# Four-layer graph network: where and when the node tables of the two edge orders are made, and where layer 0's near rows are kept

## The diff under test

The table by destination is made beside the sort: its counts stand between the groups of layer 0's projection on ACT. The table by source is made in groups of four blocks, and each group's rows are scattered as soon as it is ready. The q and k rows of layer 0 stay in SBUF (`near_qk`) instead of being read back for the two spreads. Several buffers move to make room.

```diff
 proj0_sort_act, for each group g of 13:
                 if g < NG - 1:
                     normed0(act, g + 1)
+                if g:
+                    for j in range((g - 1) * BPG, g * BPG if g < NG - 1 else NN):
+                        dst_count_act(act, 0, j)
                 act.wait_ge(S("mm0"), g + 1)
-                nc.scalar.copy(tab0[g % 2]...., psB[:, 0:3, :]....).then_inc(S("tab0"), 1)
+                nc.scalar.copy(near_qk[:, :, g * BPG:g * BPG + n, :], psB[:, 0:2, 0:n * D]....)
+                nc.scalar.copy(tab_m[g % 2][:, 0:n, :], psB[:, 2, 0:n * D]....).then_inc(S("tab0"), 1)
...
+        def dst_count_act(act, again, j):
+            r = j % 4
+            act.wait_ge(S(f"row_in{r}"), 16 * (again * DST_IN[r] + j // 4 + 1))
+            nc.scalar.activation(unread_signs[1], dst_rows[r], ACT.Sign, scale=-1.0, bias=nt_b[:, j:j + 1],
+                                 accum_out=nt_c[1][:, j + 1:j + 2]).then_inc(S("nt_counted"), 1)
+        def dst_pool(g_, again):
+            g_.wait_ge(S("keyrow_out"), 16 * (again + 1))
+            g_.wait_ge(S("dst_steps"), (again + 1) * DST_STEPS)
+            for j in range(NN):
+                if j >= 4:
+                    g_.wait_ge(S("nt_counted"), again * NN + j - 3)
+                g_.indirect_dma_start(dst_rows[j % 4], None, keyrow_t[1], bass.IndirectOffsetOnAxis(ap=nt_i[1][:, j:j + 1], axis=0))\
+                  .then_inc(S(f"row_in{j % 4}"), 16)
...
 sort_sp:
                 zeros_sp(sp, 0, ZERO_FIRST)
+                dst_keyrow_sp(sp, 0)
                 proj0_sp(sp)
...
+        def src_pool(g_):
+            for g in range(NG + ROWS_LEAD):
+                if g < NG:
+                    for j in range(g * BPG, g * BPG + nb(g)):
+                        if j == PARTS[chunk]:
+                            chunk += 1
+                            g_.wait_ge(S("tables_made"), 2 + chunk)
+                        if j >= 5:
+                            g_.wait_ge(S("nt_counted"), 2 * NN + j - 4)
+                        g_.indirect_dma_start(src_rows[j % 5], None, keyrow_t[0], ...nt_i[0][:, j:j + 1]...)
+                if g >= ROWS_LEAD:
+                    k = g - ROWS_LEAD
+                    g_.wait_ge(S("nodes_ready"), k + 1)
+                    for j in range(k * BPG, k * BPG + nb(k)):
+                        g_.indirect_dma_start(qxb_t, ...spos[0][:, j:j + 1]..., near_qk[:, 0, j, :], None)
+        def spread_dst_pool(g_):
+            g_.wait_ge(S("zeroed_a"), 16 * (IT // 2))
+            for j in range(NN):
+                g_.indirect_dma_start(qxa_t, ...spos[1][:, j:j + 1]..., near_qk[:, 1, j, :], None)
...
 pass_pool:
-                    if q is PB and b:
-                        g_.wait_ge(S("nt_counted"), i + NB)
-                        g_.sem_inc(S("pool_go"), 1)
-                        g_.indirect_dma_start(row1, None, keyrow_t[1], ...row_i[:, 0:1]...)
...
 pool:
-            nodes_pool(g_)
-            spread_pool(g_, 0, qxb_t)
+            dst_pool(g_, 0)
+            src_pool(g_)
             pass_pool(g_, PB)
-            spread_pool(g_, 1, qxa_t)
+            spread_dst_pool(g_)
 vector:
-            order_dve(v, 0)
-            node_parts_dve(v, 0)
-            masks_dve(v, 0)
-            order_dve(v, 1)
-            node_parts_dve(v, 1)
-            masks_dve(v, 1)
-            bias_dve(v, b2_0)
-            node_ends_dve(v, 0)
+            src_dve(v)
             pass_dve(v, PB)
-            node_ends_dve(v, 1)
 scalar:
+            dst_act(act, 0)
             proj0_sort_act(act)
-            nodes_act(act)
+            src_act(act)
```

More of the change, by code:

```diff
@@ L157, in graph_layers_kernel @@
         endix = [sb(f"endix{o}", [P, NB], I32) for o in range(2)]
-        spos = sb("spos", [P, NB], I32)
+        spos = [sb(f"spos{o}", [P, NB], I32) for o in range(2)]
         head_i = [sb(f"head_i{o}", [P, 1], I32) for o in range(2)]
@@ L207, in graph_layers_kernel, with spare @@
         keyin = [work[:, i * C:(i + 1) * C] for i in range(2)]
[L208 to L215, removed]
+        def spare(a, n):
+            assert a + n <= NEAR_K
+            return work[:, a:a + n]
+        NEAR_K = WORK - NN * D
+        NEAR_Q = NEAR_K - NN * D
+        near_qk = work[:, NEAR_Q:WORK].rearrange("p (a j d) -> p a j d", a=2, d=D)
+        attrs = [spare(3456 + b * KE * EF, KE * EF).rearrange("p (t w) -> p t w", w=EF) for b in range(2)]
+        attrT = spare(6784, KE // 2 * P).rearrange("p (u r) -> p u r", r=P)
         pay0 = sb("payrow", [P, KE, PW])
-        pays = [pay0, work[:, 6750:6750 + KE * PW].rearrange("p (t w) -> p t w", w=PW)]
         pcol_i = [sb(f"pcol_i{b}", [P, KE], I32) for b in range(2)]
@@ L233, in graph_layers_kernel @@
         diag2 = sb("diag2", [P, 2, P])
-        firstrow = sb("firstrow", [P, P])
+        end_rows = [sb(f"end_rows{o}", [P, 2 * P]) for o in range(2)]
+        ends_i = sb("ends_i", [P, 2], I32)
+        ends_f = sb("ends_f", [P, 2])
+        half_p = sb("half_p", [P, 1])
         down1 = sb("down1", [P, P])
@@ L277, in graph_layers_kernel @@
         unread = work[:, 3 * C:3 * C + NPAD].rearrange("p (j d) -> p j d", d=D)
-        tab0 = [tab[:, :, :], work[:, 3 * C + NPAD:3 * C + NPAD + BPG * 3 * D].rearrange("p (j w) -> p j w", w=3 * D)]
+        tab_flat = tab[:, :, :].rearrange("p j w -> p (j w)")
+        tab_m = [tab_flat[:, b * GN:(b + 1) * GN].rearrange("p (j d) -> p j d", d=D) for b in range(2)]
+        src_rows = [work[:, 0:HT].bitcast(I16), work[:, HT:2 * HT].bitcast(I16), region[:, 2 * C + HT:2 * C + 2 * HT].bitcast(I16),
+                    region[:, 3 * C + 2 * T:3 * C + 2 * T + HT].bitcast(I16), tab_flat[:, 0:HT].bitcast(I16)]
+        pays = [pay0, hst2[:, :, :].rearrange("p j d -> p (j d)")[:, 0:KE * PW].rearrange("p (t w) -> p t w", w=PW)]
+        psrow_src = [stat[:, :, :, :].rearrange("p j a h -> p (j a h)")[:, b * K * 12:(b + 1) * K * 12] for b in range(2)]
         keys_dram = dram("keys_in", [2, P, C])
@@ L344, in graph_layers_kernel @@
         passes = [PB, PA, P1, P2, P3]
-        PB.steps, PB.needs = 9, [("tables_made", 8), ("j0_out0", 48 * (NG + 1 >> 1)), ("j0_out1", 48 * (NG >> 1)), ("spread_out", 16 * NN)]
+        for q in passes:
+            q.bv, q.abig, q.st, q.psrow, q.zt, q.prod = bv, abig, st, psrow, zt, prod
+        few = PB.F * (K + 1)
+        PB.zt, PB.prod = spare(0, D * (K + 1)), spare(1792, K * D).rearrange("p (t f) -> p t f", f=D)
+        PB.bv, PB.abig, PB.st = [spare(8448 + i * few, few) for i in range(3)]
+        PB.psrow = psrow_src
+        PB.steps, PB.needs = 9, [("spread_out", 16 * NN)]
         PA.steps, PA.needs = 6, [("edges_ready", 1), ("qm_out", 16 * NG), ("spread_out", 32 * NN)]
@@ L438, in padding_dve @@
                 nc.vector.memset(restart[o][:, :, 0:1], -BIG).then_inc(S("dummies"), 1)
-            for b in range(2):
-                nc.vector.memset(psrow[b], 0.0).then_inc(S("dummies"), 1)
+            nc.vector.memset(stat[:, :, :, :], 0.0).then_inc(S("dummies"), 1)
+            nc.vector.memset(hst2[:, :, :], 0.0).then_inc(S("dummies"), 1)
             v.wait_ge(S("consts"), CONSTS)
@@ L890, in proj0_sort_pe @@
                     pe.wait_ge(S("tab0"), g)
-                for k in range(3):
-                    nc.tensor.matmul(psB[:, k, :], ones[0:1, :], bcat0[0:1, k * D:(k + 1) * D].unsqueeze(1).to_broadcast([1, BPG, D]), start=True, stop=False)
+                for k, b in ((0, 1), (1, 0), (2, 2)):
+                    nc.tensor.matmul(psB[:, b, :], ones[0:1, :], bcat0[0:1, k * D:(k + 1) * D].unsqueeze(1).to_broadcast([1, BPG, D]), start=True, stop=False)
                 pe.wait_ge(S("ht0"), g + 1)
                 for j in range(BPG):
-                    for k in range(3):
-                        ins = nc.tensor.matmul(psB[:, k, j * P:(j + 1) * P], hT[:, 0, j * P:(j + 1) * P], wcat0[:, k * D:(k + 1) * D],
+                    for k, b in ((0, 1), (1, 0), (2, 2)):
+                        ins = nc.tensor.matmul(psB[:, b, j * P:(j + 1) * P], hT[:, 0, j * P:(j + 1) * P], wcat0[:, k * D:(k + 1) * D],
                                                start=False, stop=j == BPG - 1)
@@ L924, in scatter_pool @@
                     k = g * BPG + j
-                    g_.indirect_dma_start(t, bass.IndirectOffsetOnAxis(ap=spos[:, k:k + 1], axis=0), tabs2[g % 2][:, j, a:z], None)\
+                    g_.indirect_dma_start(t, bass.IndirectOffsetOnAxis(ap=spos[1][:, k:k + 1], axis=0), tabs2[g % 2][:, j, a:z], None)\
                       .then_inc(S(f"scat_out{g % 2}"), 16)
[L931 to L949, removed]
         def edges_in(sp, what, sem):
@@ new lines, in graph_layers_kernel, with dst_act, did, do @@
+        DST_STEPS = 8 + NN
+        DST_IN = [len(range(r, NN, 4)) for r in range(4)]
+        def dst_act(act, again):
+            base = again * DST_STEPS
+            steps = [base]
+            def did(ins):
+                steps[0] += 1
+                ins.then_inc(S("dst_steps"), 1)
+            def do(ins):
```

(152 more changed lines are left out.)

257 lines of the change are left out of this document (112 added, 145 removed).

## The computation

```python
def layer0(h):                       # h = relu(layernorm(x))
    key   = (h[dst] @ Wk + bk).reshape(-1, 4, 32)
    msg   = (h[src] @ Wm + bm).reshape(-1, 4, 32)
    query = (h[src] @ Wq + bq).reshape(-1, 4, 32) / sqrt(32)
    scores = sum(query * key, axis=2)
    e = exp(scores - segment_max(scores, src)[src])
    alpha = e / segment_sum(e, src)[src] * count(src)[src][:, None]
    out = segment_sum(msg * alpha[:, :, None], dst)
    return relu(batchnorm(out @ W1 + b1)) @ W2 + b2
x = x + layer0(relu(layernorm(x)))
x = x + layer1(...)                  # edge-biased attention over dst, 8 heads
x = x + layer2(...)                  # GAT attention over dst, 4 heads
x = x + layer3(...)                  # weighted sum over dst, two products
```

## The kernel as it stood

| | us |
|---|---|
| median of three runs | 11731.74 |
| lowest and highest | 11731.05, 11731.93 |
| the profiled execution, its own time | 11731.4 |
| its span in the profile | 11729.7 |
| POOL busy | 8195.7 (70%) |
| DVE busy | 7246.8 (62%) |
| ACT busy | 5377.5 (46%) |
| PE busy | 1023.3 (9%) |
| chain that ended last: POOL, DVE, issue | 35%, 19%, 15% |

### Its profile

One profiled execution on the slowest core, in us unless ns is written; L12 is line 12 of the kernel. 1 busy time (PEld: TensorE's weight loads), 2 busy tenths in 40 slices (PEclk: granted clock), 3 DMA queues, 4 the chain that ended last, 5 costly groups with the idle time before them and its releaser, 6 DMA issues.

```text
span 11729.7 us, 40039 instructions
## 1 busy us (share of the span) xinstructions
PE 1023.3 (9%) x4194; PEld 843.3 (7%) x4194; DVE 7246.8 (62%) x7044; ACT 5377.5 (46%) x6052; POOL 8195.7 (70%) x8674
## 2 busy tenths in 40 slices
PE   4102222222000000040000000200000000000001
PEld 3002222222000000020000000200000000000001
DVE  9625555554588888848999999444444443333333
ACT  3134444443466666636666666233333333333332
POOL 0067777776777777747777776677777767777776
PEclk8555555555555555565555555555555555555555
DMA  7646666665466666636666666233333333333333
GB/s 260 221 148 209 204 211 207 206 211 173 145 213 213 214 214 214 213 103 211 223 221 222 222 222 208 71 112 113 112 111 112 112 95 105 105 105 105 105 105 105
DMA packets 791402, 1959.33 MB, mean 167 GB/s; under 512 B 213947, under 2 KB 419603, under 8 KB 790738
## 3 DMA queue, kind: packets, MB, share of 16 engines
q1 hardware_dynamic: 458010, 1136.08, 27.1%
q0 software_dynamic: 333184, 821.25, 25.2%
HBM read 1217.94 MB, written 738.73 MB: 167 GB/s over the span
## 4 chain that ended last, share of the span: by engine, by line
POOL 35%; DVE 19%; issue 15%; DMA 4%; PE 1%; ACT 1%; DVEq 0%; POOLq 0%; SPq 0%; ACTq 0%
POOL region L1256 34%; DVE work L1411 4%; DVE psB L1312 4%; DMA region<-x,ix_s 2%; DVE psR L1348 2%; DVE work L1344 2%; DVE psR L1404 2%; DVE psR L1396 2%; POOL work L1685 1%; PE psB L808 1%; DVE m_ext L1379 0%; POOL start_rows_by_dst L1115 0%; DVE psR L1357 0%; DMA region<-h,ix_s 0%; DVE psR L1382 0%
## 5 line engine op out<-in xcount | busy, mean ns | idle before, releaser
L1411 DVE TENSOR_TENSOR_SCAN work<-work,psR 128x1792 f32<-128x1792 f32 (+2 forms) x496 | 1971.2, 3974 | 92.5 <-DVE ix_s L1331 56.5
L1256 POOL DMA_INDIRECT region<-kv,ix_s x1612 | 1524.8, 946 | 497.6 <-issue 494.9
L1256 POOL DMA_INDIRECT region<-x,ix_s x1612 | 1521.0, 944 | 502.8 <-issue 458.4
L1256 POOL DMA_INDIRECT region<-qm,ix_s x1612 | 1524.0, 945 | 492.8 <-issue 489.8
L1256 POOL DMA_INDIRECT region<-k,ix_s x1612 | 1521.5, 944 | 491.3 <-issue 488.3
L1256 POOL DMA_INDIRECT region<-h,ix_s x1612 | 1521.0, 944 | 491.3 <-issue 488.8
L1312 DVE TENSOR_TENSOR_SCAN psB<-psB,work 128x1792 f32<-128x1792 f32 (+1 forms) x496 | 1485.0, 2994 | 549.8 <-ACT psB L1442 495.2
L1429 ACT COPY work<-region 128x1664 f32<-128x1664 f32 (+1 forms) x496 | 1164.2, 2347 | 1394.9 <-DMA region<-start_rows_by_dst 730.2
L1507 ACT COPY work<-work 128x1664 f32<-128x1664 f32 (+3 forms) x620 | 1573.4, 2538 | 0.0
L1506 ACT COPY psR<-work 128x128 f32<-128x128 f32 (+2 forms) x496 | 190.2, 384 | 2733.6 <-DVEq L1412 2733.6
L1344 DVE TENSOR_TENSOR work<-region,psB 128x1664 f32<-128x1664 f32 x372 | 702.0, 1887 | 770.6 <-DMA work<-keyrow,row_i 427.9
(11 more groups left out here) (306 smaller groups left out, 5345.9 us busy)
## 6 DMA issues: line engine op xcount, KB each, us to landing
region<-start_rows_by_dst SPq DMA_DIRECT2D x248, 832.0 KB, 6.6
state_p<-work SPq DMA_DIRECT2D x124, 936.0 KB, 4.8
state_p<-work SPq DMA_DIRECT2D x124, 884.0 KB, 3.9
region<-start_rows_by_src SPq DMA_DIRECT2D x124, 832.0 KB, 9.9
start_rows_by_dst<-zero_t SPq DMA_DIRECT2D x62, 1664.0 KB, 7.6
state_pA<-work SPq DMA_DIRECT2D x124, 832.0 KB, 4.9
state_p<-work SPq DMA_DIRECT2D x124, 832.0 KB, 3.5
start_rows_by_src<-zero_t SPq DMA_DIRECT2D x1, 59904.0 KB, 163.6
```

Source lines behind the costliest of these rows:

```text
L1256: g_.indirect_dma_start(rows_s[b][:, k, 0:wd_s], None, q.tabs, bass.IndirectOffsetOnAxis(ap=ix_s[b][:, k:k + 1], axis=0))\
L1411: c.do(nc.vector.tensor_tensor_scan(st[:, 0:F * (K + 1)], decay_at(q, b)[:, 0:F * (K + 1)], summed[:, 0:F * (K + 1)], 0.0, ALU.mult, ALU.add))
```

## Forecast, written ahead of the run

The prediction took the order of work as serial around the change, with GpSimd's indirect DMAs setting most of it. Its terms summed as 11732 - 77 - 28 - 122 + 37 = 11542 us, range 11490 to 11600.

## Timing with the edit

The edit saved 1.7% of the run time.

The changed kernel took 11528.92 us (median of four runs, 11526.35 to 11532.33) against 11731.83 us in the same comparison: a ratio of 0.9827 with a 95% interval of 0.981 to 0.9844. The profiled execution took 11527.12 us with a span of 11525.4 us.

A forecast was written before the change was run, and what follows sets the result against it.

The forecast's parts named there:

- Pass B: Pass B's gathers on GpSimd: 62 extra row gathers, now gone to the sort, at 1.25 us each were worth 77 us.
- The reload: Before the second spread, 29 us after pass B's last gather: keeping near rows in SBUF removes their reload, 28 us.
- Sort to pass B: Between sort and pass B: earlier gathers, 49 gathers interleaved with 49 scatters on GpSimd; 122 us allowed off 290 us.
- The loss in the sort: Layer 0's projection: 49 counts on ScalarE, some 16 us stall at group 1, about 3 us in seven groups; 37 us added.
- That the zeros ahead in the queue cause the stall: At projection group 1: destination rows queue behind 26.6 MB of zeros taking 80.7 us, so ScalarE stalls some 16 us.
- The strongest way to be slower: 49 gathers with four buffers land over 25 us each under zero stores; sort loses 260 us, about 11765 us; slower 0.03.

## Afterwards

### Why the prediction was right in its sum, and where two of its terms were off

The change made the kernel 202.9 us faster (11731.8 to 11528.9 us). The main cause is that work came off the chain of GpSimd's indirect DMAs or was packed closer in it: 127.0 us between the sort and pass B, 76.8 us in pass B, 28.8 us between pass B and the second spread, less 33.5 us that the sort lost. Another 5.2 us came off the carry of pass A. The forecast was 11542 us.

- **Pass B, forecast 77 us, measured 76.8.** The step was that GpSimd issues without a pause, so each of the 62 extra row gathers costs its slot of 1.25 us. With 62 gathers of only 16 bytes for each partition put back, pass B took 2087.4 us again, as before the change (2087.8), against 2011.0. So it is the slot, not the bytes and not the counts that left ScalarE or the copies that left VectorE.
- **The reload, forecast 28 us, measured 28.8.** Reading the near rows back after pass B, as before, made the kernel 25.2 us slower (one run). The carry step behind it hides nothing of the wait. The other 3.6 us belong to the last extra row gather and its count, which stood ahead of the old reload; the forecast didn't have them apart.
- **Sort to pass B, forecast 122 us, measured 127.0.** Of this 15.2 us are the earlier start of the counts (17.7 instead of 32.9 us after the sort's end), mostly as VectorE's comparison ahead of the first gather covers 4 blocks in 1.4 us instead of 52 in 14.2. The other 111.8 us shortened the counting and spreading from 257.1 to 145.3 us. The forecast took a chain of 98 indirect DMAs as the new limit, and it is: 98 x 1.27 = 124 us. It added 15 us for start, stalls and tail and 10 us for VectorE's masks, and 21 us came, but of another kind. No scatter waited for its table, and waits for counts were 2.7 us; 18 us are eleven indirect DMAs that stood still on GpSimd while a long VectorE instruction ran (the last section has them). That this sum came out is partly luck.
- **What shortened the counting.** Before, GpSimd idled 79.8 us until a count had freed a pair of row buffers. The forecast left open what the interleaving of gathers and scatters itself is worth, and that is little: with all gathers put ahead of all scatters the stage was only 11.5 us longer. With no interleaving, allowing five rows in flight instead of two was worth 59.6 us, with it 47.7 (the kernels with two in flight ran once each). The remaining 40.7 us lie between the old stage and one with two rows in flight and no overlap: three blocks fewer, no index copies on GpSimd ahead of each pair, and no 11.1 us wait for the whole table. No run told these apart.
- **The loss in the sort, forecast 37 us, measured 33.5, and here the parts were mis-sized.** The forecast was that ScalarE stalls some 16 us at group 1 of the projection, the first with counts ahead of its copy, behind the zeros, and then loses 3 us in each of seven groups. The trace shows 25.0 us at group 1 (its copy at 154.81 instead of 129.83 us) and then 9.1 us for all seven together, 1.3 us each. The stall was forecast too small because the zeros were issued at 56.11 instead of 48.79 us, behind the added loads of the edges, and the first gathered row came slowly (gather at 139.2, count at 147.71 us) beside the projection's stores and more zeros. The price of a group was forecast too large because the four counts of a group, 7.3 us, fit mostly in ScalarE's old wait for TensorE, which was 5.1 to 7.1 us a group. The forecast saw no slack as the copy for the sort followed the one before it without a gap; the slack lay ahead of that one. That the two errors cancel to 3.5 us is luck.
- **That the zeros ahead in the queue cause the stall** was the forecast's mechanism, and it holds more widely than it said. With the key rows written between two parts of the zeros, the stall at group 1 vanished, but ScalarE then waited 13.14 us for the projection's own stores behind the second part, and only 10.7 us came back. The key rows landed 0.9 us behind the part ahead of them there, and 1.4 us behind all 26.6 MB in the changed kernel. The Trainium skill, "DMA: Bandwidth & Descriptors", section "Queues, rings and completion order", says that each DMA engine takes the descriptors of one ring in ring order and goes round-robin between rings of different queues. The traces agree with both halves: the 403 KB write on SyncE's queue took 67.8 us, and 2.53 us when nothing was ahead of it after the sort, while GpSimd's gathers, in a queue of their own, landed in at most 8.5 us; with the zeros in two parts, the first of them ran beside the second part, which took 65.7 us, and landed in at most 10.7 us.
- **The rest.** 5.2 us came off two small DMAs in pass A's carry; the forecast had nothing of it. All seven kernels with the change have it. The change also splits the load of the edge weights, which runs beside the carry, from one DMA of 127 rows into one of 112 and one of 15. That this is the cause is likely, but no run took it back alone.

The strongest way to be slower, count gathers that land over 25 us late, didn't come: they landed in 3.8 to 8.5 us.

### What to carry to other kernels

Where one engine issues indirect DMAs back to back, count issues, not bytes: each costs its slot, however small, and each one removed is gained whole in that stage. One that is moved to where the engine idles is gained there too, less what its work costs the new place: here the sort lost 33.5 us. Before interleaving two streams, look at how many transfers the first has in flight: two rows in flight instead of five cost 47.7 to 59.6 us in the changed kernel, no interleaving 11.5 to 23.4, and interleaving can only fill what idle time is left. A large background store should not be issued in the queue in which later work waits for small writes. Splitting it in two only moved most of the wait to the next small writes; finer parts, or another queue, were not tried. And look at what VectorE runs beside a chain of indirect DMAs: its long instructions can hold them up.

### What the runs showed of the hardware

- An indirect DMA of 16 bytes for each of 128 partitions occupied GpSimd for 0.944 us and 0.30 us of issue at the median, as one of 512 bytes for each did, and landed in 2.3 us. The Trainium skill, "DMA: Bandwidth & Descriptors", section "Anatomy of one DMA — SWDGE (gpsimd) path", gives about 2.0 us fixed for each DMA plus the bytes, so an estimate of 2.0 us for these 2 KB; the trace's 2.3 us are close to it.
- Eleven of the 98 indirect DMAs in the counting stage of the changed kernel were far longer on GpSimd than their median of 0.95 us, up to 6.67 us, and add 18 us to the stage (112.5 us busy for 98, where 98 at the usual 0.965 us are 94.6). Every one began while a VectorE instruction of 1.0 to 7.1 us ran (a comparison, an index or mask step, the scan or the addition of the bias) and ended 0.8 to 1.0 us after it. The longest stood beside the 7.11 us addition of the bias. VectorE's reductions held none up: beside one of 2.29 us a gather took its usual 0.94. The two pairs, from the timelines of DVE and POOL:

```profile
606.66 7.11 DVE L1805 TENSOR_TENSOR xsb<-xsb,b 128x6656 f32<-128x6656 f32 x1
607.94 6.67 POOL L1112 DMA_INDIRECT tab<-keyrow,nt_i  x1 [0.30 <-issue]
```

```profile
537.92 2.29 DVE L1174 TENSOR_REDUCE nt_q<-region 128x16 f32<-128x2048 f32 x1
539.01 0.94 POOL L1112 DMA_INDIRECT region<-keyrow,nt_i  x1 [0.30 <-issue]
```

Without overlap the same addition held a gather for 7.41 us, and before the change a scan of 3.52 us held one for 3.29 us. The traces show this side by side; no run moved the VectorE instructions away.
